# A decoder layer on one core: selection on 128 partitions, a batch-wise final norm on two engines, and a reordered second cross stream

## The diff under test

In the second cross stream TensorE turns the output of a tile back right after the unit's scores, ahead of the turning of probabilities, and VectorE scales it after the first two additions of a unit, ahead of the others and of the copies. The selection uses 128 partitions: rows 0 to 63 hold the first 512 tokens of each (batch, expert) row, rows 64 to 127 the last 512, and beside each half lies the other one, for maximum and sum alone. Each half gives its own sorted 128; the second list is reversed by a matmul with the flipped identity, and the larger of each pair is kept, which gives the best 128 of both. Each expert's output is scattered batch by batch as it is ready. In the end there are four buffers; a batch is loaded in halves once its scatters have landed, and ScalarE scales its rows, except for the odd tiles of the last batch, which VectorE keeps. Declarations are cut from the diff.

```diff
@@ -896,8 +896,14 @@
                     for t in range(ST):
                         if LAST[XV - ST + t] + 7 == u:
                             row_stats(t)
+                    for i in range(2):
+                        if u < NU:
+                            add_relative(u, i)
+                    for v in range(XV):
+                        if LAST[v] + 3 == u:
+                            scale_output(v)
                     if u < NU:
-                        for i in range(len(UNITS[u][2])):
+                        for i in range(2, len(UNITS[u][2])):
                             add_relative(u, i)
                     for part in range(2):
                         if 1 <= u < NU + 1:
@@ -909,8 +915,6 @@
                             for v in range(XV):
                                 if LAST[v] + 1 == u:
                                     invert_xsums(v)
-                                if LAST[v] + 3 == u:
-                                    scale_output(v)
                 done(dve.drain())
                 dve.sem_inc(x_added, -XV)
                 dve.sem_inc(scores_ready, -FIRST[NU])
@@ -1258,14 +1262,15 @@
                 for u in range(NU + 4):
                     if u < NU:
                         xscore(u)
+                    for v in range(XV):
+                        if LAST[v] + 3 == u:
+                            turn_back(v)
                     for part in range(2):
                         if 1 <= u < NU + 1:
                             half = -(-TURNS[u - 1] // 2)
                             for g in (range(half), range(half, TURNS[u - 1]))[part]:
                                 xturn(u - 1, g)
                         for v in range(XV):
-                            if part == 0 and LAST[v] + 3 == u:
-                                turn_back(v)
                             if part == 1 and LAST[v] + 2 == u:
                                 xweigh(v)
                 pe.sem_inc(pt_by_act, -((TURN0[NU] + 1) // 2))
...
+        pr = sf("pr", [P, 2, HALF])
+        mine = pr[:, 0, :]
+        left = [sf("left0", [P, HALF]), sf("left1", [P, HALF])]
+        top = sf("top", [P, TOPK])
+        top_at = sf("top_at", [P, TOPK], U32)
+        row_no = sf("row_no", [P, TOPK])
+        rmax = sf("rmax", [P, 1])
+        rsum = sf("rsum", [P, 2])
+        rinv = sf("rinv", [P, 1])
...
+        def by_dve(b, t):
+
+            return b == B - 1 and t % 2 == 1
...
-            sp.dma_start(pr[:, :], logit_d.rearrange("b e n -> (b e) n")).then_inc(lg_loaded, 16)
+            for i in range(2):
+                for j in range(2):
+                    sp.dma_start(pr[ROWS * i:ROWS * i + ROWS, j, :],
+                                 logit_d.rearrange("b e n -> (b e) n")[:, HALF * (i ^ j):HALF * (i ^ j) + HALF]
+                                 ).then_inc(lg_loaded, 16)
             sp.wait_ge(x2_stored, 32)
+            sp.dma_start(flip[:, :], flip_in).then_inc(flip_loaded, 16)
...
-            sp.wait_ge(experts_done, 1)
             for b in range(B):
-                if b >= 2:
-                    sp.wait_ge(fin_stored[b % 2], 16 * (b // 2))
-                sp.dma_start(fin[b % 2][:, :, :], y_d[b * S:b * S + S, :].rearrange("(t p) d -> p t d", p=P)
-                             ).then_inc(fin_loaded[b % 2], 16)
-                if b >= 1:
-                    store_rows(sp, b - 1)
-            store_rows(sp, B - 1)
-            for i in range(min(2, B)):
-                sp.wait_ge(fin_stored[i], 16 * ((B + 1 - i) // 2))
+                sp.wait_ge(scattered[b], 16 * E)
+                for q in range(2):
+                    at = b * S + HALF * q
+                    sp.dma_start(fin[b][:, 4 * q:4 * q + 4, :],
+                                 y_d[at:at + HALF, :].rearrange("(t p) d -> p t d", p=P)
+                                 ).then_inc(fin_loaded[b][q], 16)
+            for b in range(B):
+                for q in range(2):
+                    tiles = [(i, t) for i in range(b + 1) for t in range(ST if i < b else 4 * q + 4)]
+                    sp.wait_ge(fin_by_act, sum(not by_dve(*i) for i in tiles))
+                    if b == B - 1:
+                        sp.wait_ge(fin_by_dve, sum(by_dve(*i) for i in tiles))
+                    sp.dma_start(out[b, 4 * P * q:4 * P * q + 4 * P, :].rearrange("(t p) d -> p t d", p=P),
+                                 fin[b][:, 4 * q:4 * q + 4, :]).then_inc(fin_stored, 16)
+            sp.wait_ge(fin_stored, 16 * 2 * B)
...
-                pool.wait_ge(oute_ready, 1)
-                pool.sem_inc(oute_ready, -1)
                 for b in range(B):
+                    pool.wait_ge(oute_ready, b + 1)
                     pool.indirect_dma_start(y_d, bass.IndirectOffsetOnAxis(ap=idx_s[:, b:b + 1], axis=0),
                                             oute[:, b, :], None, compute_op=ALU.add).then_inc(scattered[b], 16)
 
+                pool.sem_inc(oute_ready, -B)
...
-            act.activation(pr[:, :], pr[:, :], ACT.Exp, bias=rmax[:, :], accum_out=rsum[:, :]
-                           ).then_inc(row_exp_ready, 1)
+            for i in range(2):
+                act.activation(pr[:, i, :], pr[:, i, :], ACT.Exp, bias=rmax[:, :], accum_out=rsum[:, i:i + 1]
+                               ).then_inc(row_exp_ready, 1)
...
+            def normalize(b):
+
+                act.wait_ge(fin_scale, b + 1)
+                for t in range(ST):
+                    if not by_dve(b, t):
+                        act.activation(fin[b][:, t, :], fin[b][:, t, :], ACT.Identity, bias=fbias[:, b, t:t + 1],
+                                       scale=finv[:, b, t:t + 1]).then_inc(fin_by_act, 1)
+
             for b in range(B):
                 act.wait_ge(fin_var, b + 1)
-                act.activation(froot[:, b % 2, :], fve[:, b % 2, :], ACT.Sqrt).then_inc(fin_root, 1)
+                act.activation(froot[:, b, :], fve[:, b, :], ACT.Sqrt).then_inc(fin_root, 1)
+                normalize(b)
...
-            dve.wait_ge(lg_loaded, 16)
-            done(dve.tensor_reduce(rmax[:, :], pr[:, :], AX.X, ALU.max))
+            dve.wait_ge(lg_loaded, 64)
+            done(dve.tensor_reduce(rmax[:, :], pr[:, :, :].rearrange("p a n -> p (a n)"), AX.X, ALU.max))
             dve.tensor_scalar(rmax[:, :], rmax[:, :], -1.0, None, ALU.mult).then_inc(row_max_ready, 1)
-            dve.wait_ge(row_exp_ready, 1)
-            done(dve.reciprocal(rinv[:, :], rsum[:, :]))
-            done(dve.tensor_scalar(pr[:, :], pr[:, :], rinv[:, 0:1], None, ALU.mult))
-
-            now = pr
+            dve.wait_ge(row_exp_ready, 2)
+            done(dve.tensor_tensor(rinv[:, :], rsum[:, 0:1], rsum[:, 1:2], ALU.add))
+            done(dve.reciprocal(rinv[:, :], rinv[:, :]))
+            done(dve.tensor_scalar(mine, mine, rinv[:, 0:1], None, ALU.mult))
+
+            now = mine
             for r in range(TOPK // 8):
                 eight = top[:, 8 * r:8 * r + 8]
-                done(dve.max(eight, now[:, :]))
-                done(dve.max_index(top_at[:, 8 * r:8 * r + 8], eight, now[:, :]))
+                done(dve.max(eight, now))
+                done(dve.max_index(top_at[:, 8 * r:8 * r + 8], eight, now))
                 if r < TOPK // 8 - 1:
-                    done(dve.match_replace(left[r % 2][:, :], eight, now[:, :], -1.0))
-                    now = left[r % 2]
+                    done(dve.match_replace(left[r % 2][:, :], eight, now, -1.0))
+                    now = left[r % 2][:, :]
             dve.memset(rows[:, :, E:E + 1], 0)
             dve.tensor_scalar(row_no[:, :], top_at[:, :], base_sb[:, 0:1], None, ALU.add).then_inc(picked, 1)
             dve.wait_ge(picks_turned, 1)
-            dve.tensor_copy(rows[:, :, 0:E], BANK[0][:, 0:ROWS].rearrange("p (b e) -> p b e", b=B))
-            done(dve.tensor_copy(vals[:, :, :], BANK[1][:, 0:ROWS].rearrange("p (b e) -> p b e", b=B)))
+            dve.tensor_copy(lists[:, 0, :], BANK[0][:, 0:P])
+            dve.tensor_copy(lists[:, 1, :], BANK[1][:, 0:P]).then_inc(lists_copied, 1)
+            dve.wait_ge(lists_copied, 1)
+            dve.wait_ge(lists_flipped, 1)
+            low_row, low_val = lists[:, 0, 0:ROWS], lists[:, 1, 0:ROWS]
+            high_row, high_val = BANK[2][:, 0:ROWS], BANK[2][:, ROWS:2 * ROWS]
+            dve.tensor_tensor(above[:, :], low_val, high_val, ALU.is_ge)
+            done(dve.tensor_tensor(best_row[:, :], low_row, high_row, ALU.subtract))
+            done(dve.tensor_tensor(best_row[:, :], best_row[:, :], above[:, :], ALU.mult))
+            done(dve.tensor_tensor(best_row[:, :], best_row[:, :], high_row, ALU.add))
+            dve.tensor_copy(rows[:, :, 0:E], best_row[:, :].rearrange("p (b e) -> p b e", b=B))
+            done(dve.tensor_tensor(vals[:, :, :].rearrange("p b e -> p (b e)"), low_val, high_val, ALU.max))
             dve.sem_inc(picks_done, 1)
             NT = B * P
 
@@ -1492,39 +1536,45 @@
                         copy_tokens()
 
                     dve.wait_ge(y_full, b + 1)
```

(80 more changed lines are left out.)

## The program it belongs to

```python
# cross-attention
QEr = jnp.einsum('bhsd,ld->bhsl', q, Er_s)
Srel = _skew(QEr)
attn = (QK + Srel) / math.sqrt(dh)
attn = jax.nn.softmax(jnp.where(causal, attn, -jnp.inf), axis=-1)
out = jnp.einsum('bhst,bhtd->bhsd', attn, v)
# experts
logits = jnp.einsum('bsd,de->bse', x, Wg) + bg
probs = jax.nn.softmax(logits, axis=-2)            # over the 1024 tokens
vals, idx = jax.lax.top_k(jnp.transpose(probs, (0, 2, 1)), 128)
tok = x[bidx, idx]
h = jax.nn.relu(jnp.einsum('bekd,edo->beko', tok, w1) + b1b)
h = jax.nn.relu(jnp.einsum('bekd,edo->beko', h, w2) + b2b)
h = jnp.einsum('bekd,edo->beko', h, w3) + b3b
outputs = jnp.zeros((B, S, O)).at[bidx, idx].add(h * vals[..., None])
# ends with
x = _layernorm(x + outputs)
```

## Baseline

| what | value |
|---|---|
| median of three executions | 4421.03 us (4416.5 to 4429.57) |
| profiled execution, its own time | 4421.36 us |
| its span | 4419.6 us |
| TensorE busy | 3878.7 us (88%) |
| VectorE busy | 2499.9 us (57%) |
| ScalarE busy | 1573.0 us (36%) |
| VectorE's last expert output starts | 4333.82 us |
| load of one batch of y_d, issue to landing | 9.3 us |
| store of one batch of the output | 7.5 us |
| scatter of one batch of an expert | 5.5 us |
| VectorE adding and taking the maximum, 128 x 512 | 0.69 us |
| ScalarE exponential of 128 x 768 | 0.94 us |
| VectorE per batch in the end: statistics, aggregation, scaling | 4.85, 0.64, 3.74 us |

### Profiler output for the unedited kernel

One profiled execution on the slowest core, in us unless ns is written; L12 is line 12 of the kernel. 1 busy time (PEld: TensorE's weight loads), 2 busy tenths in 40 slices (PEclk: granted clock), 3 DMA queues, 4 the chain that ended last, 5 costly groups with the idle time before them and its releaser, 6 DMA issues. The chain is left out here.

```text
span 4419.6 us, 90910 instructions
## 1 busy us (share of the span) xinstructions
PE 3878.7 (88%) x36922; PEld 2372.6 (54%) x36922; DVE 2499.9 (57%) x4789; ACT 1573.0 (36%) x3188; POOL 908.0 (21%) x1023
## 2 busy tenths in 40 slices
PE   6999987899999878999998789999988819999992
PEld 3667544556665346566653566766545504444441
DVE  3777435777773357777723677777246762222224
ACT  2444135744441357444413674444137600000000
POOL 2333101123330011233300112333001102222220
PEclk8999999999999989999999899999998959999996
DMA  8333258634332686333327853433278414454445
GB/s 252 109 90 90 87 222 308 201 104 113 90 85 86 261 293 196 94 109 96 98 76 285 283 168 112 119 95 106 77 281 278 152 60 121 109 132 116 130 114 171
DMA packets 286223, 659.45 MB, mean 149 GB/s; under 512 B 24336, under 2 KB 90816, under 8 KB 282576
## 3 DMA queue, kind: packets, MB, share of 16 engines
q1 hardware_dynamic: 270160, 616.08, 43.2%
q0 software_dynamic: 15344, 35.46, 4.2%
q10 hardware_dynamic: 320, 2.23, 0.1%
HBM read 384.84 MB, written 210.11 MB: 135 GB/s over the span
## 5 line engine op out<-in xcount | busy, mean ns | idle before, releaser
L504 ACT ACTIVATE sc<-sc,nmax 128x1024 f32<-128x1024 f32 x516 | 591.7, 1147 | 797.6 <-DVE nmax L730 797.2
L461 POOL TENSOR_SCALAR sc<-sc,pinv 128x1024 f32<-128x1024 f32 x516 | 577.4, 1120 | 1230.0 <-DVE pinv L738 1217.2
L860 DVE CUSTOM_DVE_ANT_0 sc<-psum,big 128x896 f32<-128x896 f32 (+7 forms) x512 | 362.1, 754 | 217.5 <-PE psum L1221 170.7
L1039 PE MATMUL psum<-pts,wct 32*64 32x256 f32 x8192 | 458.6, 376 | 3.9 <-issue 3.9
L1039 PE MATMUL psum<-xall,wct 32*64 32x256 f32 x8192 | 457.6, 376 | 0.0
L1024 PE MATMUL psum<-xt,w_all 128*128 128x256 f32 x1792 | 415.7, 385 | 23.4 <-PEq L1021 23.4
L504 ACT ACTIVATE sc<-sc,xmax 128x896 f32<-128x896 f32 (+7 forms) x512 | 394.1, 772 | 49.8 <-DVE xmax L860 45.4
L755 DVE STREAM_TRANSPOSE pts<-sc 128x1024 f32<-128x1024 f32 (+3 forms) x342 | 333.6, 975 | 131.4 <-PE psum L1039 87.6
L1024 PEld LDWEIGHTS psum<-xt,w_all 128*128 128x128 f32 x1792 | 332.5, 190 | 128.2 <-issue 66.8
L730 DVE CUSTOM_DVE_ANT_0 sc<-psum,table_a 128x1024 f32<-128x1024 f32 x258 | 312.5, 1211 | 130.1 <-PE psum L986 114.2
L1039 PEld LDWEIGHTS psum<-pts,wct 32*64 32x64 f32 x8192 | 309.5, 132 | 100.8 <-issue 49.9
(11 more groups left out here) (160 smaller groups left out, 5553.0 us busy)
## 6 DMA issues: line engine op xcount, KB each, us to landing
wct<-xall SPq DMA_DIRECT2D x576, 128.0 KB, 2.4
big<-skew_d SPq DMA_DIRECT2D x48, 1024.0 KB, 5.4
w_sb<-w_dram SPq DMA_DIRECT2D x48, 1024.0 KB, 5.4
big<-skew_d SPq DMA_DIRECT2D x48, 768.0 KB, 4.4
big<-skew_d SPq DMA_DIRECT2D x32, 896.0 KB, 4.6
big<-skew_d SPq DMA_DIRECT2D x32, 640.0 KB, 5.2
w_all<-wqkv_dram SPq DMA_DIRECT2D x33, 512.0 KB, 3.6
skew_d<-wct SPq DMA_DIRECT2D x8, 2048.0 KB, 8.1
```

What stands on the lines that cost most here:

```text
L461: pool.tensor_scalar(sc[k % 4][:, :], sc[k % 4][:, :], pinv[:, k % 4:k % 4 + 1], 1.0, ALU.mult, ALU.mult).then_inc(probs_scaled, 1)
L504: act.activation(tile, tile, ACT.Exp, bias=least, scale=-1.0, accum_out=total).then_inc(probs_ready, 1)
L860: dve.tensor_tensor_reduce(scx[u % 2][:, at], SCORES[:, at], skw[u % 4][:, at], -XSCALE, BIG, ALU.add, ALU.min, xmax[:, k:k + 1]).then_inc ...
L1039: mm = pe.matmul(OSUM[HEAD[h], a, :], v_all[rows, ST * (b % GROUPS) + b // GROUPS, HEAD[h]], ptf[h][rows, QG * b:QG * b + QG], start=(b == ...
```

## A guess before measuring

The prediction saw three stretches, each with its own limit: TensorE's waits in the second cross stream, the selection, and VectorE's work at the end. Savings of 29 + 21 + 40 = 90 us gave 4331 us, 8 in 10 between 4303 and 4362.

## On the chip

The edit saved 1.7% of the run time.

The changed kernel takes 4347.7 us (4340.59 to 4353.0, four runs) against 4423.2 us for the kernel before (four runs): a ratio of 0.9826, with a 95% interval of 0.9807 to 0.9845. The profiled execution took 4347.22 us, with a span of 4345.4 us.

What follows compares the result with a forecast made beforehand.

Steps and rivals of the forecast that it cites:

- The end: Last expert output to kernel end: earlier loads, ScalarE scaling and four buffers finish at 4379, 40 us earlier than 4419.6.
- The selection: Selection TensorE waits for: 47 scans at 512 elements save 25 us, extra work gives back about 4, net 21 us.
- The cross stream: Second cross stream: earlier scaling lets weighing fit in old idle time, 0.6 us x 48 waits = 29 us.
- the forecast's strongest way to a slower kernel: Second cross stream: waiting for ScalarE's copy delays some 32 tiles per batch by 0.9 us, 115 us, 4446 us; slower 0.02.

## Review

### Why the time fell within the range forecast, and which step was wrong

The forecast was 90 us less, 4331 us; it is 75.5 us less, 4347.7 us. The main cause of the measured gain is the reworked end of the kernel, 40.6 of the 75.5 us in the traces: with it alone in the kernel before, the time fell from 4421.59 to 4382.53 us, by 39.1. That the total came out within the range is in part luck: in the third stretch, the second cross stream, a gain priced 24.5 us too low and a cost of 39.5 us that the sum left out offset each other.

**The end: forecast 40 us, measured 40.6.** The step was that VectorE's own chain sets the end, once its first load no longer waits for all scatters and ScalarE scales. Both halves hold. VectorE's statistics start 1.4 us after the last expert output has begun, where it was idle for 22.24 us before; a batch takes 8.6 us (9 forecast). With the loads held until all scatters had landed the kernel took 4357.9 us, 10.2 more; with all scaling on VectorE 4359.0 us, 11.3 more. The second of these leaves the loads where they were, so it is VectorE's work and not the transfers that sets the end. The rest of the gain, 40.6 - 10.9 - 11.5 = 18 us by the stretches of those two traces, goes with the scatter of each batch as soon as it is ready (with the loads held, VectorE still idled only 11.19 us in place of 22.24) and with the waits of 5.25 and 2.40 us for the loads of batches 2 and 3, which four buffers end; these two were not run apart.

**The selection: forecast 21 us, measured 20.** TensorE waits 59.5 us for it in place of 82.4; the selection was not run alone, so the 20 us are read from the two traces. A scan, one pass of VectorE over the rows, takes 0.69 us for 512 elements and 1.22 for 1024, as the estimate had it, and the scans save 24.4 us with the scaling and the exponential counted in; joining the lists costs 3.0 us and the load in four parts 1.4. The Trainium skill, "VectorE: DVE Perf Modes", section "The TRN2 errata", has an addition of N float32 elements take (N + 151) / 0.96 ns; carried over to a scan that is an estimate of 1.22 us for 1024 and 0.69 us for 512. By that rule halving the elements saves less than half of a scan; the trace agrees, for maxima, index scans and replacements of 64 or 128 partitions, at 0.68 to 0.70 us against 1.20 to 1.22.

**The cross stream: forecast 29 us, measured 14.0.** This is the step that failed. The forecast took 0.6 us from each of the 48 waits of the weighing for the scaled output, and set nothing in the sum against them for moving the turning back. (A unit is one pass over four heads of a row tile in the tiles 0 to 3, over two heads in the tiles 4 to 7; the turning back is the transpose that TensorE makes of a tile's weighed output, for VectorE to scale; a cross part is a batch from its first to its second norm.) Two errors hide in the step, of opposite sign:

- The early scaling was priced too low. With the turning back at its old place and the scaling early, the four cross parts take 53.5 us less than before, and the kernel takes 4307.7 us. The forecast held part of the saving back because ScalarE was said to be nearly full in these units; in the kernel before it was busy for 3.13 of 4.37 us and 3.56 of 5.63 us in two of them (tiles 2 and 3). It also left out the clock, which fell in 12 groups of heads before and, with the turning back at its old place, in none behind the first units of a batch: the two units in which it fell took 10.63 to 10.68 us together, against 9.57 us where it stayed full in the kernel with the changed end alone, whose cross stream is the same. That makes about 13 of the 53.5 us, an estimate from 12 x 1.07. The scaling needed no earlier turning back: at its old place, behind half of the turnings of probabilities, that is ready when VectorE has made its second addition.
- The early turning back costs 39.5 us of the cross parts beside the early scaling (the kernel goes from 4307.7 to 4347.7 us) and brings no gain beside the late one (with the scaling late and the turning back early, the kernel took 4369.5 us, and the cross parts 8.4 us more than before). It needs ScalarE's copy of the weighed output, and that copy stands behind the last exponential of the unit before. TensorE now waits 35.4 us in 56 waits for it, against 1.5 in 4. It was the forecast's strongest way to a slower kernel, priced at one exponential in every one of 32 tiles per batch, 115 us. It came true in part: 30.3 of the 39.5 us lie in the first unit of tile 4 (over four groups of heads and four batches), 5.1 in tile 1 and 3.5 behind the last units of the four batches. In the first unit of tile 4 the copy stands behind the four exponentials of tile 3, 0.71 us each, while TensorE has scores for two heads only to make; it takes 5.19 us without a change of clock, against 3.87 with the turning back at its old place. In the tiles 5 to 7 the periods stayed nearly as they were.

That it is the copy's place, and no lack of time on ScalarE, was shown by moving the copy ahead of the last exponential, with the turning back still early: 4313.1 us, 34.7 of the 40.0 us won back, and 4.8 us of waits. The Trainium skill, "TensorE: Matmul & The Clock Gate", section "Step-by-step: what each phase is for", says that weight loads are pulled ahead but matmuls stay in program order. By that rule turnings whose inputs are ready cannot pass a turning back that waits. The trace agrees: 16 of them begin 0.16 us behind it, at 3422.24, after a wait of 1.23 us.

The loss is larger than the waits that are listed for it, and part of that is TensorE's clock. In batch 3 the first unit of tile 4 takes 6.83 and 6.77 us where the granted clock falls to 1.2 GHz (0.60 of 2.4 GHz from 3422 to 3425.5) and 5.19 us where it stays full, some 1.6 us each; 16 turnings take 3.15 us there against 1.09 + 1.04 us in two eights with the turning back at its old place. The same fall stands in the kernel before (0.58 from 3434.5 to 3438.5), whose TensorE had idled 1.74 and 1.84 us ahead of the weighing in the two units in front of it. With the turning back, or the copy, moved, the clock fell nowhere in the second cross stream past its first units. The cross part of the changed kernel has six such falls behind the first units, which makes about 10 of the 39.5 us, an estimate from 6 x 1.6. Without a fall that unit is 1.3 us longer than with the turning back at its old place, near the wait of 1.23 us; in 16 such units that is about 21 us, an estimate. The rest lies in tile 1 and at the end of the batches and was not taken apart further.

### What to carry to other kernels

Moving a consumer earlier in one engine's order is safe only as far as its producer is early in the order of its own engine: look up where that producer stands before moving, and test each engine's move by itself, since here one of two moves was worth 53.5 us and the other took 39.5 of it back. A freed wait can also be worth more than its length when the stretch behind it sits at a lower clock. For a tail, ask which engine's chain remains when all transfers start as early as their data allow: each microsecond on that chain, late start or extra work, moved the end by nearly one.

### What the runs showed that had not been expected

Idle stretches of 1.74 and 1.84 us in two units in a row went with a fall of the granted clock from 2.4 to 1.2 GHz for a few us, in every group of heads but the first of each batch in the kernel before, 12 times; with the turning back at its old place and the scaling early, the waits of these two units for the scaled output were 0.19 us and less, those for the scores 0.67 us and less, and the clock stayed full there. Such waits do not bring the fall each time: the wait of 1.23 us of the turning back stands in all twelve groups of the changed kernel, and the clock fell in six; in two more traces of the same cross code it fell 4 and 7 times. What decides it stays open. And the sum of an engine's listed waits did not measure a reordering: between the changed kernel and the one with the turning back at its old place, the waits of the turning back, the weighing and the scores fell by 33.9, rose by 2.2 and rose by 10.9 us, 20.8 us net, while the cross parts shortened by 39.5.
